# Clearing the slot table during the attention, and loading the experts' weights one expert at a time

**Profiler page.** The page is one execution under the profiler, slowest core; times in us unless marked ns, Lnnn a source line. Parts: engine busy times, 40 slices in busy tenths (PEclk is TensorE's granted clock), DMA queues, the critical chain, the costliest instruction groups (busy, mean ns, idle before and its releaser), DMA issues. The chain is left out here.

```text
span 896.7 us, 14306 instructions
## 1 busy us (share of the span) xinstructions
PE 757.7 (84%) x4309; PEld 487.7 (54%) x4310; DVE 568.1 (63%) x1374; ACT 409.1 (46%) x891; POOL 245.1 (27%) x327
## 2 busy tenths in 40 slices
PE   4688998999999999999999999928724999999930
PEld 3566654656655565564555554315624986666620
DVE  7746868688778777858787872035601455566646
ACT  3124554556556666666666667914101332222203
POOL 6334272510721060052000101110372003333323
PEclk9659999999999999999999999957965999999975
DMA  3845134150160023016000000049972012232345
GB/s 123 197 131 139 30 96 118 37 131 1 37 177 2 1 67 76 1 37 152 2 1 1 2 1 1 1 150 309 288 240 68 1 41 92 88 94 91 92 131 185
DMA packets 46667, 76.99 MB, mean 86 GB/s; under 512 B 5983, under 2 KB 27231, under 8 KB 45743
## 3 DMA queue, kind: packets, MB, share of 16 engines
q1 hardware_dynamic: 37455, 57.72, 23.9%
q0 software_dynamic: 5184, 14.72, 4.8%
q10 hardware_dynamic: 3968, 3.80, 1.3%
HBM read 42.40 MB, written 33.45 MB: 85 GB/s over the span
## 5 line engine op out<-in xcount | busy, mean ns | idle before, releaser
L543 ACT ACTIVATE probs<-scores 128x512 f32<-128x512 f32 (+3 forms) x609 | 290.8, 536 | 195.4 <-PE scores L675 178.0
L767 DVE TENSOR_REDUCE mx<-max_ps 128x1 f32<-128x512 f32 (+3 forms) x576 | 308.7, 594 | 76.2 <-PE max_ps L637 74.9
L637 PE MATMUL max_ps<-k_stack,q_stack 96*128 96x512 f32 (+3 forms) x832 | 256.8, 369 | 12.6 <-DVE mx L767 5.7
L675 PE MATMUL scores<-q_stack,k_stack 98*128 98x512 f32 (+3 forms) x609 | 232.1, 393 | 6.5 <-DMA q_stack<-m_rows 3.5
L637 PEld LDWEIGHTS max_ps<-k_stack,q_stack 96*128 96x128 f32 x832 | 150.1, 200 | 132.3 <-DVE mx L767 83.8
L695 PE MATMUL pv_ps<-probs,v_ones 128*17 128x512 f32 (+3 forms) x1280 | 150.8, 543 | 3.2 <-ACT probs L543 1.3
L675 PEld LDWEIGHTS scores<-q_stack,k_stack 98*128 98x128 f32 x609 | 116.8, 194 | 46.3 <-ACT probs L543 27.4
L450 POOL TENSOR_SCALAR_AFFINE_SELECT probs<-probs 128x512 f32<-128x512 f32 x64 | 40.8, 638 | 341.0 <-ACT probs L543 340.9
L1139 POOL DMA_INDIRECT token_y<-ys,dest x47 | 45.7, 971 | 137.6 <-DVE dest L1498 89.4
L1178 ACT ACTIVATE silu<-gu_ps 128x176 f32<-128x176 f32 x79 | 25.0, 317 | 118.4 <-PE gu_ps L1271 42.5
L1261 PE MATMUL gu_ps<-w_up_sb,xg_t 128*128 x188 | 67.9, 484 | 0.3 <-ACT xg_t L1198 0.3
(11 more groups left out here) (172 smaller groups left out, 776.4 us busy)
## 6 DMA issues: line engine op xcount, KB each, us to landing
kq_split<-kq_stage SPq DMA_DIRECT2D x96, 128.0 KB, 2.4
k_stack<-kq_split SPq DMA_DIRECT2D x8, 768.0 KB, 6.1
q_stack<-kq_split SPq DMA_DIRECT2D x32, 192.0 KB, 4.5
xg<-slot_x SPq DMA_DIRECT2D x47, 130.0 KB
slot_x<-blank SPq DMA_DIRECT2D x11, 520.0 KB, 8.0
w_up_sb<-w_up SPq DMA_DIRECT2D x4, 1408.0 KB
w_dn_sb<-w_dn SPq DMA_DIRECT2D x4, 704.0 KB
x_raw<-xT SPq DMA_DIRECT2D x4, 512.0 KB, 6.0
```

Source lines behind the costliest of these rows:

```text
L543: nc.scalar.activation(probs[:, s % 2, h, off:CH], score_bank(n)[:, off:CH], ACT.Exp)\
L637: ins = nc.tensor.matmul(max_ps[:, n % MAX_BANKS, at:at + keys], q_stack[0:STACK, u % 4, h, tile * P:(tile + 1) * P], k_stack[0:STACK, pai ...
L675: nc.tensor.matmul(score_bank(n)[:, off:CH], k_stack[:, 2 * g + h // 2, b * P:(b + 1) * P], q_stack[:, u % 4, h, off:CH], start=True, stop ...
L767: last = nc.vector.tensor_reduce(mx[:, u % 2, h * TPC + tile, column:column + 1], max_ps[:, n % MAX_BANKS, at:at + keys], AX.X, ALU.max)
```

**Timings so far.**

| what | value |
|---|---|
| median of 3 runs | 898.23 us (896.82 to 901.51) |
| the profiled execution: its time, its span | 898.47 us, 896.7 us |
| TensorE matmuls busy | 757.7 us (84%) |
| VectorE busy | 568.1 us (63%) |
| ScalarE busy | 409.1 us (46%) |
| GpSimd busy | 245.1 us (27%) |
| mean granted TensorE clock | 0.916 |
| bytes moved by DMA | 76.99 MB, mean 86 GB/s |

**Reference program.**

```python
x = L0_attn_x                                           # (1, 2048, 256)
x = _layernorm(x + _L0_attn_ref(x, ...), axis=-1)       # causal softmax attention
...
scores = jax.nn.softmax(t @ gate_w.T, axis=-1)          # t: (2048, 256), 16 experts
weights, indices = jax.lax.top_k(scores, TOP_K)         # TOP_K = 2
for e in range(N_EXPERTS):
    w_e = jnp.sum(jnp.where(indices == e, weights, 0.0), axis=-1)
    y = y + _swiglu(t, w1[e], w3[e], w2[e]) * w_e[:, None]
z = _swiglu(t, sw1, sw3, sw2)                           # the shared experts
x = _layernorm(x + y + z)
```

**Change tried.** The table `slot_x` and its blank tile move from `build_experts` to `build_attention`. GpSimd prepares the blank tile before the first attention step, and SyncE issues the twelve clears two steps apart from the beginning of the third chunk of queries. In `build_experts` the experts' weights come in 16 pairs of transfers and no longer in four; the pair of expert e, from e = 2 on, is issued once 2(e - 1) shared items have gone through the first product. TensorE's wait ahead of the slot tiles counts the new number of transfers, and the wait of the scatter for the clears is gone, since the attention part ends only after them.

```diff
+    clear_at = {first_step[2 * UNITS_PER_CHUNK] + 2 * n: n for n in range(-(-slot_x.shape[0] // (RING * P)))}
...
+            def clear_slots(n):
+                sp.wait_ge(blank_ready, 3)
+                rows = slice(n * RING * P, min((n + 1) * RING * P, slot_x.shape[0]))
+                tiles = (rows.stop - rows.start) // P
+                sp.dma_start(slot_x[rows].rearrange("(i p) n -> p i n", p=P), blank[:, 0:tiles]).then_inc(slots_cleared, 16)
...
+                if s in clear_at:
+                    clear_slots(clear_at[s])
+            sp.wait_ge(slots_cleared, 16 * len(clear_at))
             sp.wait_ge(x1_stored, 16 * NCH)
...
             load_tokens(0)
+            nc.gpsimd.memset(blank[:], 0.0).then_inc(blank_ready, 1)
+            pool.wait_ge(blank_ready, 1)
+            nc.gpsimd.memset(blank[:, :, slot_x.shape[1] - 3:slot_x.shape[1] - 2], -1.0).then_inc(blank_ready, 1)
+            pool.wait_ge(blank_ready, 2)
+            pool.wait_ge(spare_loaded, 16)
+            nc.gpsimd.tensor_copy(blank[:, :, slot_x.shape[1] - 4], spare[:]).then_inc(blank_ready, 1)
...
-            sp.wait_ge(zeros_ready, 3)
-            for j in range(0, SLOTS, RING):
-                n = min(RING, SLOTS - j)
-                sp.dma_start(slot_x[j * P:(j + n) * P].rearrange("(i p) n -> p i n", p=P),
-                             blank[:, 0:n]).then_inc(slots_cleared, 16)
-            for e in range(0, EXPERTS, 4):
-                sp.dma_start(w_up[:, e:e + 4], t["w_up"][:, e:e + 4]).then_inc(experts_loaded, 16)
-                sp.dma_start(w_dn[:, e:e + 4], t["w_dn"][:, e:e + 4]).then_inc(experts_loaded, 16)
+            for e in range(EXPERTS):
+                if e >= 2:
+                    sp.wait_ge(pe_gu, 2 * (e - 1))
+                sp.dma_start(w_up[:, e:e + 1], t["w_up"][:, e:e + 1]).then_inc(experts_loaded, 16)
+                sp.dma_start(w_dn[:, e:e + 1], t["w_dn"][:, e:e + 1]).then_inc(experts_loaded, 16)
             sp.wait_ge(scattered, 16 * TOP_K * TT)
...
-            pool.wait_ge(slots_cleared, 16 * ((SLOTS + RING - 1) // RING))
...
-                    pe.wait_ge(experts_loaded, 16 * 2 * 4)
+                    pe.wait_ge(experts_loaded, 16 * 2 * EXPERTS)
```

More of the change, by code:

```diff
@@ L48, with build_attention @@
 RAW_BUFS = 3
-def build_attention(nc, t, x1_dram):
+def build_attention(nc, t, x1_dram, slot_x):
     S, E = t["x"].shape
@@ L199, in build_attention @@
         out_t = sb("out_t", [P, CH])
+        blank = sb("blank", [P, RING, slot_x.shape[1]])
+        spare = sb("spare", [P, RING])
         recip = sb("recip", [P, TPC, GH])
@@ L258, in build_attention @@
         x1_stored = sem("x1_stored")
+        blank_ready = sem("blank_ready")
+        spare_loaded = sem("spare_loaded")
+        slots_cleared = sem("slots_cleared")
         block = ctx.enter_context(nc.Block())
@@ L355, in store_piece @@
                     sp.wait_ge(kq_stored[1], 16 * 6 * (piece // 2 + 1))
+            sp.dma_start(spare[:], t["consts"][:, t["consts"].shape[1] - RING:]).then_inc(spare_loaded, 16)
+            def clear_slots(n):
[3 more added lines that the diff above has]
+                sp.dma_start(slot_x[rows].rearrange("(i p) n -> p i n", p=P), blank[:, 0:tiles]).then_inc(slots_cleared, 16)
             load_chunk(1)
@@ L885, with build_experts @@
 RING = 4
-def build_experts(nc, t, x1_dram, out):
+def build_experts(nc, t, x1_dram, slot_x, out):
     S, E = out.shape
@@ L899, in build_experts @@
     TOKEN, BEST, WEIGHTS, ROW = E, E + 1, E + 2, E + 4
-    slot_x = nc.dram_tensor("slot_x", (SLOTS * P, ROW), F32, kind="Internal").ap()
     token_y = nc.dram_tensor("token_y", (TOP_K * S + RING * P, E), F32, kind="Internal").ap()
@@ L933, in build_experts @@
         ones_b = sb("ones_b", [P, P], BF16)
-        blank = sb("blank", [P, RING, ROW])
         power = sb("power2", [P, TPC])
@@ L980, in build_experts @@
         experts_loaded = sem("experts_loaded")
-        zeros_ready = sem("zeros_ready")
-        slots_cleared = sem("slots_cleared")
         consts2_ready = sem("consts2_ready")
@@ L1026, in build_experts @@
         token_no = consts[:, 336:336 + TT]
-        spare_row = consts[:, 336 + TT:]
         def logit_bank(b):
@@ L1109, in _ @@
             nc.gpsimd.memset(member[:, TT, :], 0.0).then_inc(consts2_ready, 1)
-            nc.gpsimd.memset(blank[:], 0.0).then_inc(zeros_ready, 1)
-            pool.wait_ge(zeros_ready, 1)
-            nc.gpsimd.memset(blank[:, :, BEST:BEST + 1], -1.0).then_inc(zeros_ready, 1)
             pool.wait_ge(consts2_ready, 4)
@@ L1119, in _ @@
                                     pattern=[[1, P]], channel_multiplier=-1).then_inc(consts2_ready, 1)
-            pool.wait_ge(small_loaded, 32)
-            nc.gpsimd.tensor_copy(blank[:, :, TOKEN], spare_row).then_inc(zeros_ready, 1)
             pool.wait_ge(slots_ready, 1)
-            pool.wait_ge(slots_cleared, 16 * ((SLOTS + RING - 1) // RING))
             for b in range(TT // TPC):
@@ L1542, in build_program @@
     x1_dram = nc.dram_tensor("x1_rows", out.shape, F32, kind="Internal").ap()
-    build_attention(nc, t, x1_dram)
-    build_experts(nc, t, x1_dram, out)
+    slots = (out.shape[0] * TOP_K + EXPERTS * (P - 1)) // P
+    slot_x = nc.dram_tensor("slot_x", (slots * P, out.shape[1] + 4), F32, kind="Internal").ap()
+    build_attention(nc, t, x1_dram, slot_x)
+    build_experts(nc, t, x1_dram, slot_x, out)
 def layout(inputs):
```

**Estimate beforehand.** TensorE's shared items were taken as the bound, with 31.3 us of gaps from late instruction loads; small gaps 12.4 us, long gap 12.5 us and clock 2 us, against 2 us in the attention, made about -25 us: 873 us, range 861 to 892.

**After the run.** New time over old: 1.0046, so close to no change.

| | median | runs | range |
|---|---|---|---|
| before, same session | 899.77 us | 42 | 893.1 to 931.35 us |
| changed | 902.02 us | 42 | 896.53 to 909.07 us |

The ratio of the changed kernel to the kernel before is 1.0046, with a 95% interval of 1.0025 to 1.0067: a little slower, where 873 us were forecast. It compares the means of the executions in the fast state (898.48 and 902.62 us; six of the kernel before, over 1.5% above its fastest, are left out), so it isn't the quotient of the two medians, which is 1.0025. The profiled execution took 901.56 us, and its span is 899.8 us (before 898.47 and 896.7 us).

A forecast was written before the change was run, and what follows sets the result against it.

The forecast's parts named there:

- late instruction loads: Shared items of the expert part: TensorE's four gaps, 31.3 us together, read as instruction loads queued behind the DMA transfers.
- they fall where the DMA engines are full: Shared items: the gaps lie where DMA engines are full, 80% busy at 650 us, with TensorE working 2.46 us of 10.
- three small gaps: Shared items: gaps of 3.93, 3.91 and 4.57 us should mostly go, giving back 12.4 us.
- two thirds of the long one: Shared items: of the 18.93 us gap 12.5 us should go; part of it lies under the scatter alone.
- 2 us for the clock: TensorE around the long gap of the shared items: the half clock there gives back some 2 us.
- 2 us of cost in the attention: Attention: twelve clears, a blank tile on GpSimd (1 us) before its first mask, and delayed fetches or q loads cost 2 us.
- no data of the item is missing: Shared items: in the four gaps, 31.3 us together, TensorE lacks no data of the item.
- The other side: Scatter's small packets alone starve instruction loads, gaps stay, each clear stalls attention about half a microsecond: 904 us; slower 0.06.
- The weights of the last expert: End of the shared items: the last weight pair, issued four items before the end, lands in time.

**Why the prediction was wrong.**

The shared items of the expert part have gaps in which TensorE waits, 31 us in all. The prediction took them for late instruction loads that queue behind full DMA engines, and gave back 25 us of them for taking 6.1 MB of clears out of the stage and spreading 8.4 MB of weights. The measured ratio is 1.0046 (1.0025 to 1.0067).

**The main cause: the gaps belong to the scatter, which the change leaves as it is.** Before the change they were 31.3 us; afterwards they are 35.8 us, and the shared items take 104.2 us where they took 103.8. GpSimd scatters 4096 token rows into the slot table with 32 indirect transfers, issued back to back, one per 1.27 us, for 40 us. With the scatter held back until the shared items are done, these items took 68.7 us and not 104.2. With the scatter merely spaced, at one transfer per shared item of 1.9 us, they took 68.7 us too, and the changed kernel fell to 882.49 us (0.9819 of before). In the changed kernel as it stands the last gap ends at 692.28 us, some 6 us after GpSimd's last issue began.

**The step that failed: the gaps were laid to full DMA engines ("they fall where the DMA engines are full").** Of the 25 us forecast, 12.4 were to come from three small gaps and 12.5 from two thirds of the long one, all for traffic taken away; 2 us for the clock and 2 us of cost in the attention cancelled. That the gaps lie where the DMA engines are full was true of the three small gaps and false of the long one. In the trace before, the stretch from 670 to 680 us has this row (length; TensorE, weight loads, VectorE, ScalarE and GpSimd busy us; granted clock, DMA share, GB/s):

```profile
670.00:680.00 10.00, 0.00 (x0) 0.00 (x0) 0.00 (x0) 0.00 (x0) 7.56 (x9) 0.50 0.31 109
```

The DMA engines are 31% busy, four engines do nothing, and GpSimd alone works, on the scatter. The row was at hand. The prediction counted only a third of the long gap to the scatter, with nothing measured to split it. What settles it for the small gaps too is a run made later: in the kernel before with its scatter held back, clears and weights filled the DMA engines to 92% from 650 to 660 us, and TensorE worked 10 us of 10. Its shared items took 68.4 us, as against 68.7 us in the changed kernel with the spaced scatter. Full DMA engines cost the shared items nothing that these runs show.

**Late instruction loads were the wrong mechanism too.** The changed kernel has no instruction packet on TensorE's load queue between 639.5 and 694 us, which looks like a starved queue. But it ran 128 matmuls in that time, and with the spaced scatter it ran 129 between the same two loads, in 20.7 us. And the gaps ended ahead of the load: TensorE went on at 668.44 and at 692.28 us. In the kernel before, too, it went on at 684.44 us, and no instruction packet had moved on any queue since 665 us; this could be read before the change was run. The prediction also took it that "no data of the item is missing" in the gaps, as the chain calls the longest "issue", a wait for nothing that the profile shows. The data were missing. Rows of ScalarE and VectorE in the kernel before show it (start us, length us, idle time before):

```profile
683.70 0.32 ACT L1178 ACTIVATE silu<-gu_ps 128x176 f32<-128x176 f32 x1 [22.10 <-remote]
684.05 0.34 DVE L1449 TENSOR_TENSOR hidden<-silu,gu_ps 128x176 f32<-128x176 f32 x1 [22.00 <-ACT silu L1178]
```

TensorE's next instruction, at 684.44 us, turns the very rows that VectorE had finished at 684.39. All three engines had stood, and the first to stir was ScalarE.

The Trainium skill, page "Runtime: NRT & Kernel Launch", section "Instruction fetch mechanics", says that the sequencer fetches its program in blocks of 16 KiB or 256 instructions while it runs the one before. This agrees with the trace, where the queue's 32 packets carry 0.52 MB, 16 KB each, and TensorE runs 257 instructions on average between two of them. A single interval can differ (164 to 341 in the changed kernel).

What the trace shows in place of that is a late signal. A product that TensorE had finished at 659.30 us raised its counter at 691.52 us; SyncE, which waited for this count, went on at 691.53 us and ScalarE at 691.54 us. Outside the scatter, and in every run with the scatter held back or spaced, the counter was raised within 0.02 us. TensorE's signals came through in order, with the last four of those held up in a burst of 0.2 us, while ScalarE's and VectorE's signals took 0.02 to 0.05 us in the middle of the scatter. Why a dense run of GpSimd's indirect transfers holds up TensorE's signals no run here shows: whether it is the issue on GpSimd, the descriptors or the small packets stays open, as only the spacing and the time of the scatter were varied.

**The other side was named, and given 6 in 100.** The strongest way to the slower side was told as "the scatter's small packets alone starve the instruction loads, the gaps stay as they are", with half a microsecond lost in the attention for each of the twelve clears, which gave 904 us. The gaps stayed, and the measured time is 902.02 us. That this comes so near is in part luck: the scatter alone is right, the instruction loads are wrong, and no trace shows the stalls by the clears. The chance was set far too low for a rival that one row of the trace supported better than the main reading.

**The small loss.** With the clears moved and the weights loaded as before, the ratio was 1.0042 (1.0012 to 1.0071), so the loss goes with the clears or their blank tile. Its size is uncertain, as the two medians of 42 executions differ by 2.25 us (0.25%) only. Single profiles can't place it by their totals: in three kernels whose programs are the same up to there, the shared products began at 620.0, 627.4 and 629.8 us. Part of this is the clock: the granted clock fell to half (1.2 GHz) at some 418 to 421 us in all three, for 3.4 us in the first and for 10.2 us in the other two. The clears are an unlikely cause: the stretch of the attention that holds all twelve took 158.6 to 158.8 us in five kernels, and 158.0 to 159.6 us in the three without them. The better candidate is the blank tile, whose three GpSimd instructions, 1.3 us, stand ahead of the first mask. Three of four profiles with it early show a mean granted clock of 0.50 to 0.66 at 90 to 100 us (1.2 GHz for most of it), none of four without it is below 1.00 (2.4 GHz). The half clock there costs 1 to 3 us. Prepared later, the blank tile gave 1.0018 (0.9983 to 1.0053), which excludes neither reading, so the cause of the 0.46% stays open. The prediction's 2 us for the attention lie inside what was measured with the clears moved alone (0.42%, or 3.8 us; by its interval 1.1 to 6.4 us).

**What held.** The weights of the last expert, issued at 723.3 us, came in time for the slot tiles (first product at 732.6 us), and the clears beside the attention cost nothing that the traces show. Both were right and gained nothing, because neither had been what the shared items waited for.

**What to carry to other kernels.**

Before moving traffic out of a stage with gaps, look for a stretch in which the gap goes on while that traffic is absent; one such row says that something else makes it. When several engines resume at the same instant, look for the signal that they share, and for who was active until then; here it was a back-to-back run of indirect transfers on GpSimd. Spacing them by TensorE's own progress, one wait per transfer, took the kernel before to 2.0% below its time (0.9796, 0.9751 to 0.9842), and the changed kernel to 1.8% below that of the kernel before (0.9819, 0.9782 to 0.9856).

**What the runs showed of the hardware.**

- While GpSimd issued 32 indirect transfers of 128 rows 1.27 us apart, TensorE's counters were raised up to 32.2 us late, in order and at last in a burst, although the DMA engines were only 27.5% busy; at one transfer per 1.9 us, with the DMA engines 74% busy, they were raised within 0.02 us and no gap appeared. ScalarE's and VectorE's signals weren't held up.
- Clears and weights at 92% DMA share (250 GB/s) beside the shared items' products (650 to 660 us, scatter held back) slowed TensorE by nothing that the rows show: 68.4 us for the shared products against 68.7 us with the weights spread.
- The start of the expert part varied by 9.8 us (620.0 to 629.8 us) between profiles of programs that are the same up to there, in part by how long the clock stayed at half near 420 us (3.4 or 10.2 us), so a profile of one execution can't place a difference of 0.5%.
